# Copy and low part of x's second block, and the first maximum of x, moved ahead of the first product

## The diff under test

On ScalarE the copy xT of x's second block moves from behind the first unit's gates to ahead of them. On VectorE the low part of x's second block moves from the end of sweep 0 to ahead of the first product, and with it the maximum of x's first block. On TensorE the product that clears half of the last unit's Z moves from ahead of the third unit to between the first and the second, with its waits.

```diff
             act_x_high(act, 1)
+            act_xT(act, 1)
...
-                if not now:
-                    act_xT(act, 1)
...
+            dve_x_low(dve, 1)
+            dve_x_most(dve, 0)
             product(0, 0, 0)
             scan(0, 0, 0)
-            dve_x_most(dve, 0)
             product(0, 0, 1)
...
             dve_delta(dve, 0, 1, 0)
-            dve_x_low(dve, 1)
             h(0, 1, 1)
...
             for b, c in UNITS:
-                if (b, c) == UNITS[2]:
-                    pe.wait_ge(x_high_made, BLOCKS)
-                    pe.wait_ge(xT_copied, BLOCKS)
-                    pe_clear_z(pe, *UNITS[-1], z_cleared, [1])
                 pe.wait_ge(x_high_made, b + 1)
                 pe.wait_ge(z_started[b][c], GATES)
                 for g in ORDER:
...
+
+                if (b, c) == UNITS[0]:
+                    pe.wait_ge(x_high_made, BLOCKS)
+                    pe.wait_ge(xT_copied, BLOCKS)
+                    pe_clear_z(pe, *UNITS[-1], z_cleared, [1])
```

## The computation

```python
xW = jnp.einsum('ntd,dg->ntg', x, Wx) + b
def step(carry, xw_t):
    prev_h, prev_c = carry
    a = xw_t + prev_h @ Wh
    i = jax.nn.sigmoid(a[:, :Hd])
    f = jax.nn.sigmoid(a[:, Hd:2 * Hd])
    o = jax.nn.sigmoid(a[:, 2 * Hd:3 * Hd])
    g = jnp.tanh(a[:, 3 * Hd:])
    next_c = f * prev_c + i * g
    next_h = o * jnp.tanh(next_c)
    return ((next_h, next_c), next_h)
...
x = x + hs
```

## The kernel as it stood

| | |
|---|---|
| time, median of 3 | 112.28 us (112.02 to 112.66) |
| span of the profiled execution, slowest core | 110.3 us |
| VectorE busy | 100.0 us, 91% |
| ScalarE busy | 88.7 us, 80% |
| TensorE busy, products | 87.1 us, 79% |
| GpSimd busy | 4.1 us, 4% |
| chain that ended last | VectorE 57%, ScalarE 19%, issue 12%, DMA 7%, TensorE 3% |

### Its profile

One profiled execution on the slowest core, in us unless ns is written; L12 is line 12 of the kernel. 1 busy time (PEld: TensorE's weight loads), 2 busy tenths in 40 slices (PEclk: granted clock), 3 DMA queues, 4 the chain that ended last, 5 costly groups with the idle time before them and its releaser, 6 DMA issues.

```text
span 110.3 us, 2020 instructions; the slowest of 8 cores (109.3 to 110.3 us)
## 1 busy us (share of the span) xinstructions
PE 87.1 (79%) x668; PEld 63.1 (57%) x668; DVE 100.0 (91%) x252; ACT 88.7 (80%) x221; POOL 4.1 (4%) x29
## 2 busy tenths in 40 slices
PE   5975994878889888898878988869678896579940
PEld 2443683557557575575656776656566684355830
DVE  0596579999999999999999999999999999998992
ACT  0693895788889888898899987878679999999860
POOL 7330000000000000000000000000000000000000
PEclk9999999999999999999999999999999999999996
DMA  2991920000000000000000000000000000000050
GB/s 63 179 270 60 296 85 0 0 9 3 0 0 0 0 0 6 0 0 0 0 0 6 3 0 0 0 0 6 0 0 3 0 0 0 6 0 0 0 191 3
DMA packets 1742, 3.27 MB, mean 30 GB/s; under 512 B 186, under 2 KB 708, under 8 KB 1732
## 3 DMA queue, kind: packets, MB, share of 16 engines
q1 hardware_dynamic: 1280, 2.36, 7.2%
q10 hardware_dynamic: 452, 0.79, 3.3%
HBM read 2.63 MB, written 0.52 MB: 29 GB/s over the span
## 4 chain that ended last, share of the span: by engine, by line
DVE 57%; ACT 19%; issue 12%; DMA 7%; PE 3%; SPq 1%; DVEq 0%
DVE cell L484 21%; DVE product L472 8%; DMA wx<-Wx 7%; DVE H_int L496 7%; ACT gates L408 6%; DVE H L500 5%; ACT gates L405 3%; ACT tanh_cell L429 3%; ACT forget L424 3%; DVE delta L525 3%; DVE delta L512 2%; PE Z L941 2%; ACT gates L411 2%; DVE low_change L570 1%; DVE delta L519 1%
## 5 line engine op out<-in xcount | busy, mean ns | idle before, releaser
L292 PE MATMUL Z<-delta,wh_round 128*128 128x256 f16 x352 | 46.1, 274 | 13.3 <-DVE delta L525 3.8
L292 PEld LDWEIGHTS Z<-delta,wh_round 128*128 128x128 f16 x352 | 31.6, 98 | 26.5 <-DVE delta L512 8.1
L405 ACT ACTIVATE gates<-Z 128x256 f32<-128x256 f32 (+1 forms) x52 | 19.9, 384 | 5.5 <-PE Z L292 3.5
L484 DVE TENSOR_TENSOR_SCAN cell<-gates,cell,product 128x256 f32<-128x256 f16 (+1 forms) x20 | 14.9, 744 | 0.1
L472 DVE TENSOR_TENSOR product<-gates 128x256 f16<-128x256 f16 (+1 forms) x40 | 13.5, 338 | 1.4 <-ACT gates L411 1.4
L411 ACT ACTIVATE gates<-Z 128x512 f16<-128x512 f32 x24 | 14.4, 598 | 0.5 <-PE Z L941 0.5
L429 ACT ACTIVATE tanh<-cell 128x256 f16<-128x256 f32 x24 | 10.0, 418 | 5.1 <-DVE cell L484 4.2
L429 ACT ACTIVATE tanh_cell<-cell 128x256 f32<-128x256 f32 x28 | 11.7, 419 | 3.0 <-DVE cell L484 2.3
L484 DVE TENSOR_TENSOR_SCAN cell<-gates,product 128x256 f32<-128x256 f16 (+1 forms) x20 | 13.7, 684 | 0.1
L414 ACT ACTIVATE gates<-Z 128x768 f32<-128x768 f32 x16 | 13.0, 812 | 0.0
L496 DVE SCALAR_TENSOR_TENSOR H_int<-gates,tanh 128x256 int16<-128x256 f16 x24 | 9.8, 410 | 0.5 <-ACT tanh L429 0.5
(11 more groups left out here) (92 smaller groups left out, 125.6 us busy)
## 6 DMA issues: line engine op xcount, KB each, us to landing
wh<-Wh SPq DMA_DIRECT2D x2, 512.0 KB, 5.1
wx<-Wx SPq DMA_DIRECT2D x2, 256.0 KB, 5.5
wx<-Wx ACTq DMA_DIRECT2D x2, 256.0 KB, 7.4
x_rows<-x SPq DMA_DIRECT2D x1, 256.0 KB, 3.1
x_rows<-x ACTq DMA_DIRECT2D x1, 256.0 KB, 5.4
out<-y_rows SPq DMA_DIRECT2D x1, 256.0 KB, 2.9
out<-y_rows SPq DMA_DIRECT2D x2, 128.0 KB, 2.2
b_rows<-b ACTq DMA_DIRECT2D x1, 4.0 KB
```

What stands on the lines that cost most here:

```text
L292: mm = nc.tensor.matmul(z_of(b, target, g), gate_w(w, k, g, target), moved, start=False, stop=True, skip_group_check=True)
L405: nc.scalar.activation(gate_of(tiles, b, c, G), z_of(b, c, G), ACT.Tanh, scale=DOWN).then_inc(s.gate_done[b][c], 1)
L484: nc.vector.tensor_tensor_scan(out=cell[c][:, t], data0=kept, data1=(product_16 if cheap else product)[c][:, t], initial=start, op0=ALU.mu ...
```

## Forecast, written ahead of the run

Three engines were taken to limit in turn where the change acts. Only the clearing product adds, plus 0.1 to 0.4 us, say 0.15, carried unchanged to the end: 112.4 us, range 111.8 to 112.9.

## On the chip

Run time stayed within half a per cent, up by 0.41%.

The kernel after took 112.73 us (median of 22 runs), the kernel before 112.22 us (22 runs): ratio 1.0041, 95% interval 1.0023 to 1.0059, so 0.46 us slower (0.0041 x 112.22). The ratio is worked out from fast runs alone, which leaves out one of the kernel after (114.13 us), and is not the quotient of the two medians.

The account below looks back on a forecast made before the run.

Parts of the forecast that it names:

- Where TensorE limits: TensorE's first sixteen products of x run slowly, 3.48 us; ScalarE's second-unit I and F gates at 13.29 us wait for them.
- The copy gives nothing: Moving the copy of xT takes about 0.48 us off ScalarE, but the gates behind it wait for TensorE anyway.
- What leaves VectorE gives nothing: On VectorE, 0.6 to 0.7 us of maximum and 0.64 us of x_low leave gaps that stay empty, waiting for ScalarE.
- The new place on VectorE costs nothing: Both moved pieces, from 10.86 to about 12.1 us, fit in VectorE's wait before its product at 12.31 us.
- The feared way to 113.1 us: x's second block late on some core: copy and VectorE pieces delay first product 0.4 us, plus 0.4 us for clearing.
- The size of what is added: Clearing product, 0.39 us long, now ahead of the second unit: plus 0.1 to 0.4 us at its gates, say 0.15.
- The discount for a rise of the pace: At the second unit's gates, the added time is less where TensorE's pace rises before that unit ends; no separate size.

## Review

### Why the prediction was right or wrong

A unit is one block of 256 steps with one half of the hidden units. The main cause of the measured 0.46 us: the product that clears half of the last unit's Z, 512 columns long, now stands ahead of the second unit's products, which ScalarE waits for on the cores that end last. With it alone put back the loss was gone (ratio 0.9983, 0.9956 to 1.0010, against 1.0041 for the whole change).

- Where TensorE limits. Said: the first sixteen products of x run at a low pace, and the second unit's gates wait for them. It held where it sets the time: with the change the slowest core waited 0.63 and 0.47 us for TensorE ahead of these gates. It was read from one core, though. Before the change four of eight cores had the second unit's I and F gates 1.50 us behind the first's, just what ScalarE's own list took with the copy in it, and the core that was read had 1.61 us, only 0.11 us more. With the copy moved and the clearing product alone put back, that distance fell to 1.02 us on one core. "The copy gives nothing" is true of the core that ended last there, which still took 1.71 us, eight products at the low level; as a statement about ScalarE it is not, and that it came out in the time is in part luck.
- What leaves VectorE gives nothing. Said: the waits for ScalarE stay, empty. Shown: 1.34 us of idle time where the maximum stood and 0.56 us where x_low stood, on the slowest core after; with both pieces put back alone the ratio was 1.0046, as with the whole change. The second unit's gates were followed by 96.97 to 97.10 us to the end on each core of either kernel.
- The new place on VectorE costs nothing. Held for the time: on seven of eight cores the first product starts 0.02 to 0.04 us behind the end of the first unit's gates (on the slowest at 11.94 us), against 0.03 us before. On the core with the earliest gates it starts 0.27 us behind them, and from the second unit's gates to the end that core took at most 0.13 us longer than the others. The feared way to 113.1 us, a second block of x so late that these pieces hold up the first product by 0.4 us, showed on no core of the profiled execution.
- The size of what is added. This is the term that was off: plus 0.1 to 0.4 us, "say plus 0.15". The measured plus 0.46 us lies above that. The direction was right, and 112.4 us is 0.33 us under the measured 112.73 us, within the range. The clearing product was sized at 0.39 us, its duration in its old place, where TensorE had reached the 2.4 GHz level. In its new place it met the 1.2 GHz level on seven of eight cores, lasted 0.60 us there, and on six of them put 0.65 us between the two units (2.36 against 1.71 us): issued twice, it cost 0.42 us more at the low level and 0.22 us more at the high one, so 0.42 us of the 0.65 are its columns and the rest comes around it. The Trainium skill, "TensorE: Matmul & The Clock Gate", section "Wait — 56ns, not 53.3ns?", has 512 columns start 426.7 ns apart at the low and 215.7 ns apart at the high level; the traces agree, with 0.42 and 0.22 us.
- The discount for a rise of the pace. Said: less where the pace rises before the second unit ends. With the change it rose in time on two cores of eight in the profiled execution (distances 1.30 and 1.52 us) and on the other six not before the second unit's gates. The time is that of the slowest core, so with six of eight at the low level it got no discount. The same page of the Trainium skill, section "What's actually happening", says that the point of the rise varies from run to run. The traces agree: core 2 had a distance of 1.30 us in the execution with the whole change and 2.36 us in the one with the two VectorE pieces put back, which has the same list of products on TensorE. It also varied between the cores of one execution (1.30 and 2.36 us).
- Why 0.46 and not 0.65 us. Between the slowest cores of the two profiled executions the distance grew by 0.75 us (1.61 to 2.36), but the first unit's gates came 0.38 us earlier (11.68 and 11.30 us), so the second unit's came 0.37 us later. The cores differ in when the weights Wx land and when the pace rises, and the slowest of eight isn't each time one with the full 0.65 us on top. This is argued from two executions, not shown.

### What to carry to other kernels

Size a moved instruction by the state of its engine in the new place, not in the old: the same 512 columns took about 0.42 us ahead of the second unit and 0.22 us where TensorE had reached its high level. Work taken off the busiest engine is worth nothing where that engine waits next anyway; look for the wait behind the gap. And lay the distance between two fixed events of all cores side by side before pricing a change from the slowest one: the time is a maximum over cores that are limited by different engines.

### What the runs showed of the hardware

The mean granted clock reads 1.00 in stretches where products of 256 columns come 0.21 us apart (1.2 GHz) as well as where they come 0.11 us apart (2.4 GHz), so in these traces the level is told by the distance of the products. Cores that run the same program in one execution reach the high level at quite different points: with the change, core 2 had it at 10.20 us and core 1 not yet at 13.45 us. With two products of zeros put ahead of the first product of x, four passes of 1.92 us together, all eight cores had it by the second unit (distances 1.29 to 1.51 us), but the kernel took 0.93% more than before: on the slowest core the first gates came 1.01 us later and the distance was 0.85 us shorter than with the change alone.
